# Two steps of a scan round in another order: TensorE's transposes ahead of the up projections, VectorE's sum of the exponentials behind its sum of the scores

## The chip, the cores and the metric

One Trainium2 chip, of which the kernel uses one core. The metric is the device time of one execution in microseconds (us). A measurement of this kernel can tell a change of about 0.3% from none.

## What is computed

The input x has 2 x 4096 tokens of 256 channels, all in float32. After a layer norm, the result is x plus two branches: a log-step scan whose step is a small attention over four lanes of each token, and a mixture of 2 shared and 16 routed experts (gelu, top 4 of 16).

```python
def _combine(left, right, W):
    q = left.reshape(B, T, LANES, hd)
    k = right.reshape(B, T, LANES, hd)
    v = ((left + right) @ W).reshape(B, T, LANES, hd)
    scores = jnp.einsum('btld,btmd->btlm', q, k) * hd ** (-0.5)
    att = jax.nn.softmax(scores, axis=-1)
    z = jnp.einsum('btlm,btmd->btld', att, v)
    z = _rms_norm(z) / denom
    return left + z.reshape(B, T, C)
...
    d = 1
    while d < T:
        shifted = jnp.concatenate([ident, x[:, :-d]], axis=1)
        x = _combine(shifted, x, W)
        d *= 2
...
    up_r = jnp.einsum('th,reh->tre', xt, routed_up)
    act = jax.nn.gelu(up_r, approximate=False) * gate[:, :, None]
    routed = jnp.einsum('tre,rhe->th', act, routed_down)
...
    x = x + attention_branch(xn) + experts(xn)
```

The change touches the stage that runs the scan (12 doubling steps) with the experts mixed into it.

## The kernel before

The tokens lie in 16 chunks of 512. A first stage (to about 272 us of the trace) loads and turns weights, forms the orthogonal matrix of the scan, normalises, and makes the router's gates. The last stage (from about 3180 us) multiplies the branches, projects and stores. Between them is the scan stage: 12 steps of 16 chunks, 192 **rounds**, written as a loop of 16 **bodies** of 12 rounds (u = 0 to 11), the last body outside the loop. Each engine has its own `a_round` (TensorE from L821, ScalarE from L909, VectorE from L1062, GpSimd before them), and the engines are held together by semaphores alone. The order of the work on an engine is the order in which `a_round` calls its helpers; no scheduler moves anything.

In round u the engines work on different chunks of the pipeline. A chunk that is "n ahead" is the one whose own round comes n rounds later.

- **GpSimd (POOL)**: for the chunk four ahead it adds left and right side (`both`, L701) once VectorE has made the products of the chunk three ahead, and forms `rel` (L710); for the round's own chunk it writes the new state (`X`, L718), and for the next the inverse rms (`r_rms`, L692), which waits for ScalarE's squares.
- **TensorE (PE)**: the `down` projections of two experts (L817), `first_lane` (L764), the second half of the transposes three ahead (`turn(i, u + 3, 1)`, L756), `other_lanes` (L771), `values` two ahead (L782), the `up` projections of two experts (L804), and the first half of the transposes four ahead (`turn(i, u + 4, 0)`, L756). A half is four 128x128 transposes of `both` into the PSUM bank `T_BANK`, of which there is one. `up` waits until the expert two before it has left its bank, that is, for VectorE's `gate_hidden` (L1050).
- **ScalarE (ACT)**: `exp` two ahead (L872) and the gelus of the experts of the round before (L906), exp first in odd rounds and gelus first in even ones, so that one table load a round is enough; the copy of the transposes' second half (L858), twelve score sums (`sum_scores`, L866), sixteen scalings of the own chunk (`scale`, L893), the copy of the first half of the transposes four ahead (L858), and sixteen squares of the next chunk (`square`, L886).
- **VectorE (DVE)**: `weigh` (L1014, two instructions), `largest` (L977), `add_first` (L1028), `add_pairs` (L1036), `shift` (L982), `add_lanes` (L1043), the products for ScalarE and its own (L947), `sum_exps` (L987), `sum_scores` (L969), the gates of the experts of the round before (L1050), `invert_sums` (L991) and `take_shares` (L996). `shift` feeds ScalarE's exp, and `sum_exps` of the same round waits for it. GpSimd's `rel` waits for `take_shares`.

The experts are spread over rounds 0 to 9: one up projection in rounds 0 and 5, two in the others, none in 10 and 11. VectorE's gates come one round later, `down` two rounds later. In rounds 0, 1 and 11 VectorE has no gate to compute.

```python
def sum_exps(i, u):
    dve.wait_ge(score_exp, UNROLL * i + u + 1)
...
def turn(i, u, h):
    if h == 0:
        pe.wait_ge(both_ready, n + 1)
    wait_past(pe, both_copied, 2 * n + h)
...
def up(i, e):
    if e >= 2 + N_SHARED:
        pe.wait_ge(gated_ready, N_ROUTED * i + e - 2 - N_SHARED + 1 + GATES)
```

Of the kernel before, what the change touches and what calls it, by code (L numbers as in the profile page):

```python
# [47 lines left out]
UNROLL = STEPS * CHUNKS // BODIES  # L48
# [8 lines left out]
def build(nc, x, w_up, w_v, w_proj, identity, w_scan_raw, shared_up, shared_down, routed_up, routed_down,  # L57
          router_w, out):
    with ExitStack() as ctx:
# [518 lines left out]
        def experts_of(u):  # L578

            return range(u * N_EXP // EXPERT_ROUNDS, (u + 1) * N_EXP // EXPERT_ROUNDS) if 0 <= u < EXPERT_ROUNDS else range(0)  # L580
# [21 lines left out]
        def wait_past(eng, semaphore, count):  # L602

            if not isinstance(count, int) or count > 0:
                eng.wait_ge(semaphore, count)
# [9 lines left out]
        with nc.Block() as block:  # L615
# [131 lines left out]
            def _(pe):  # L747
                def turn(i, u, h):

                    n = UNROLL * i + u  # L750
# [3 lines that stand above are left out]
                    for k in range(KC):  # L754
                        for t in range(2):
                            mm = pe.transpose(ps[T_BANK][:, (2 * k + t) * P:(2 * k + t + 1) * P],  # L756
                                              both[:, 2 * h + t, k * P:(k + 1) * P], ident[:, :])
                    mm.then_inc(both_turned, 1)

                def first_lane(i, u):  # L760

                    wait_past(pe, z_pe_copied, UNROLL * i + u)
                    for k in range(KC):
                        pe.matmul(z_pe, both_t[u % 3][:, k, PE_TILE * P:(PE_TILE + 1) * P],  # L764
                                  w_scan[:, k, 0:HD].unsqueeze(1).broadcast_to([P, LANES, HD]), start=(k == 0), stop=False)

                def other_lanes(i, u):

                    pe.wait_ge(mixed_ready, UNROLL * i + u + 1)
                    for m in range(MD):  # L770
                        mm = pe.matmul(z_pe, ident[:, :], mixed[:, PE_TILE, :, m * HD:(m + 1) * HD],  # L771
                                       start=False, stop=(m == MD - 1))
                    mm.then_inc(z_pe_ready, 1)

                def values(i, u):

                    n = UNROLL * i + u
                    pe.wait_ge(both_copied, 2 * n + 2)
                    wait_past(pe, v_free, n)
                    for t in range(G):  # L780
                        for k in range(KC):
                            mm = pe.matmul(ps[V_BANKS[t // 2]][:, (t % 2) * C:(t % 2 + 1) * C],  # L782
                                           both_t[u % 3][:, k, t * P:(t + 1) * P], w_scan[:, k, :],
                                           start=(k == 0), stop=(k == KC - 1))
                    mm.then_inc(v_ready, 1)

                def token_values(i):

                    pe.wait_ge(xt_loaded, 16 * i + 16)
                    for t in range(G):  # L790
                        for k in range(KC):
                            mm = pe.matmul(ps[H[t // 2]][:, (t % 2) * C:(t % 2 + 1) * C], exp_xt[:, k, t * P:(t + 1) * P],
                                           v_t[:, k, :], start=(k == 0), stop=(k == KC - 1))
                    mm.then_inc(v_formed, 1)

                def up(i, e):
                    if e == 0:
                        pe.wait_ge(v_copied, i + 1)
                    if 2 <= e < 2 + N_SHARED:
                        pe.wait_ge(hidden_ready, N_EXP * i + e - 1)  # L800
                    if e >= 2 + N_SHARED:
                        pe.wait_ge(gated_ready, N_ROUTED * i + e - 2 - N_SHARED + 1 + GATES)
                    for k in range(KC):
                        mm = pe.matmul(ps[H[e % 2]][:, :], up_t[:, e, k, :], exp_xt[:, k, :],  # L804
                                       start=(k == 0), stop=(k == KC - 1))
                    mm.then_inc(up_ready, 1)

                def down(i, e):
                    if e < N_SHARED:
                        pe.wait_ge(hidden_ready, i * N_EXP + e + 1)  # L810
                    else:
                        pe.wait_ge(gated_ready, i * N_ROUTED + e - N_SHARED + 1 + GATES)
                    if e == 0:
                        pe.wait_ge(part_ready, i + 1)
                    for t in range(G):

                        mm = pe.matmul(ps[Y[t // 2]][:, (t % 2) * C:(t % 2 + 1) * C], hidden_of(e)[:, t * P:(t + 1) * P],  # L817
                                       down_t[:, e, :], start=(e == 0 and t % 2 == 0), stop=(e == N_EXP - 1),
                                       skip_group_check=True)
                    if e == N_EXP - 1:  # L820
                        mm.then_inc(y_ready, 1)  # L821

                def a_round(i, u, last):
                    for e in experts_of(u - 2):
                        down(i, e)
                    if not last or u + 1 < UNROLL:
                        first_lane(i, u + 1)
                    if not last or u + 3 < UNROLL:
                        turn(i, u + 3, 1)
                    if not last or u + 1 < UNROLL:  # L830
                        other_lanes(i, u + 1)
                    if not last or u + 2 < UNROLL:
                        values(i, u + 2)
                    if u == 0:
                        token_values(i)
                    for e in experts_of(u):
                        up(i, e)
                    if not last or u + 4 < UNROLL:
                        turn(i, u + 4, 0)

                pe.sem_inc(both_turned, 2)
                pe.wait_ge(w_split, 1)
# [99 lines left out]
            def _(dve):  # L942
# [15 lines left out]
                def products_for_dve(i, u, last=False):  # L958
                    n = UNROLL * i + u
                    if u == 1 and isinstance(i, int) and not last:  # L960
                        dve.wait_ge(score_raw, n)
                    else:
                        wait_past(dve, z_ready, n - 1)
                    products(prod, 0, G - ACT_TILES, u).then_inc(prod_ready, 1)

                def sum_scores(i, u):
                    n = UNROLL * i + u
                    dve.wait_ge(prod_ready, n + 1)
                    nc.vector.tensor_reduce(score[u % 2][:, 0:DVE_ROWS, 1:LANES],  # L969
                                            prod[:, 0:DVE_ROWS * MD, :].rearrange("p (a m) d -> p a m d", m=MD),  # L970
                                            AX_X, ALU.add).then_inc(score_raw, 1)

                def largest(i, u):
                    n = UNROLL * i + u
                    dve.wait_ge(score_raw, n + 1)
                    dve.wait_ge(score_act, n + 1)
                    nc.vector.tensor_reduce(s_max[u % 2][:, :], score[u % 2][:, :, :], AX_X, ALU.max).then_inc(score_max, 1)  # L977
# [84 lines left out]
                def a_round(i, u, last):  # L1062
                    mixes, shifts, scores = (not last or u + ahead < UNROLL for ahead in (1, 2, 3))
                    if mixes:
                        weigh(i, u + 1, last)
                    if shifts:
                        largest(i, u + 2)
                    if mixes:
                        add_first(i, u + 1)
                        add_pairs(i, u + 1)  # L1070
                    if shifts:
                        shift(i, u + 2)
                    if mixes:
                        add_lanes(i, u + 1)
                    if scores:
                        products_for_act(i, u + 3)
                        products_for_dve(i, u + 3, last)
                    if shifts:
                        sum_exps(i, u + 2)
                    if scores:  # L1080
                        sum_scores(i, u + 3)
                    for e in experts_of(u - 1):
                        if e >= N_SHARED:
                            gate_hidden(i, e)
                    if shifts:
                        invert_sums(i, u + 2)
                        take_shares(i, u + 2)
                    if u == UNROLL - 1:
                        add_experts(i)
# [172 lines left out]
```

## Time and profile before

| what | value |
|---|---|
| runs of the kernel before | 3305.52, 3315.47 (median), 3316.34 us |
| profiled execution | 3302.74 us, span of its trace 3300.9 us |
| busy, share of the span | PE 85%, DVE 90%, ACT 83%, POOL 59% |
| slices of the span that the scan fills | DVE 9 tenths or more, ACT 8 to 9, PE 8 to 9, POOL 6 |
| mean granted TensorE clock | 0.938 |
| ACT idle before copying transposes (L858), whole span | 190.7 us, ended by PE's transposes L756 |
| DVE idle before the sum of the exponentials (L987), whole span | 88.2 us, 44 times, at most 3.2 us, ended by ACT's exp |
| DMA | 111 GB/s in the mean |

The busy row says that in the scan three engines are near full at once, so that the shares alone do not tell which of them paces it; for that one body of the loop is taken and its idle time listed engine by engine. Of a busy engine, the time of an instruction is not always work: an instruction that has started can stand still, and shows then as a long one.

### The profile page before, as it was taken

The page shows a single profiled execution, that of the slowest core. Times are in us where ns is not written, and L with a number is a line of the kernel's source. Part 1 is how long each engine was busy: PE and PEld are TensorE (multiplying, and loading weights), DVE is VectorE, ACT ScalarE, POOL GpSimd, SP SyncE. Part 2 cuts the span into 40 slices and gives each one's busy share as a digit, 9 for nine tenths or more (in the row PEclk, how much of TensorE's full clock was granted, in tenths as well). Part 3 has the DMA queues.
Part 4 walks back from the last instruction along what each step waited for, and adds up shares of the span by engine and source line. Part 5 has one row for each costly group of instructions (what it writes and reads, how often), then busy time and mean ns, then how long its engine had stood idle before and what let it go on. Part 6 is the DMA issues. An engine that isn't in the chain of part 4 may idle for free. (4 is left out here: it accounts for less than half of the span.)

```text
span 3300.9 us, 58140 instructions
## 1 busy us (share of the span) xinstructions
PE 2815.0 (85%) x11920; PEld 2128.4 (64%) x11920; DVE 2972.7 (90%) x3609; ACT 2753.6 (83%) x15215; POOL 1960.3 (59%) x813
## 2 busy tenths in 40 slices
PE   6996888888888888888898988898988889888877
PEld 5884666666666666666665666666666666666656
DVE  4776999999999999999999999999999999999942
ACT  1223999999999999999898999999998989999961
POOL 0002666766666666666666666666666666666643
PEclk9998999999999999999898999999999989999989
DMA  5553334342434343333434343333333343333326
GB/s 157 156 156 78 106 91 123 91 132 82 125 92 116 104 109 105 104 107 87 124 86 125 90 115 108 100 113 98 107 97 112 93 119 95 109 109 99 106 80 236
DMA packets 129328, 366.56 MB, mean 111 GB/s; under 512 B 19760, under 2 KB 24128, under 8 KB 129088
## 3 DMA queue, kind: packets, MB, share of 16 engines
q1 hardware_dynamic: 123968, 347.17, 37.1%
q10 hardware_dynamic: 5120, 17.30, 1.3%
q14 instruction: 226, 1.85, 0.2%
q8 instruction: 14, 0.23, 0.0%
HBM read 216.02 MB, written 148.37 MB: 110 GB/s over the span
## 5 line engine op out<-in xcount | busy, mean ns | idle before, releaser
L692 POOL TENSOR_TENSOR r_rms<-ms,neg_half 128x16 f32<-128x16 f32 x192 | 680.6, 3545 | 590.9 <-ACT z_sq L886 583.7
L804 PE MATMUL ps<-exp_xt,up_t 128*128 128x512 f32 x1152 | 623.0, 683 | 235.7 <-DVE hidden L1050 194.0
L893 ACT ACTIVATE z<-z,r_rms 128x64 f32<-128x64 f32 x3072 | 753.0, 338 | 5.6 <-POOL r_rms L692 5.6
L886 ACT ACTIVATE z_sq<-z 128x65 bf16<-128x65 f32 x3072 | 740.6, 252 | 0.0
L782 PE MATMUL ps<-w_scan,both_t 128*128 128x256 f32 x3072 | 703.7, 383 | 0.7 <-ACT both_t L858 0.7
L1014 DVE TENSOR_TENSOR prod<-ps,s_exp 128x1536 f32<-128x1536 f32 x384 | 656.9, 1752 | 13.2 <-PE ps L782 7.2
L782 PEld LDWEIGHTS ps<-w_scan,both_t 128*128 128x128 f32 x3072 | 592.1, 193 | 84.7 <-ACT both_t L858 1.1
L886 ACT ACTIVATION_READ_ACCUMULATOR z_sq<-z 128x1 f32 x3072 | 599.7, 195 | 0.0
L804 PEld LDWEIGHTS ps<-exp_xt,up_t 128*128 128x128 f32 x1152 | 236.2, 216 | 537.6 <-DVE hidden L1050 258.6
L866 ACT ACTIVATE prod_act<-prod_act 128x64 f32<-128x64 f32 x2304 | 553.1, 248 | 10.7 <-DVE prod_act L947 10.7
L817 PE MATMUL ps<-down_t,hidden 128*128 128x256 f32 x2304 | 525.3, 380 | 0.0
L718 POOL TENSOR_TENSOR X<-left,z 128x1024 f32 (+1 forms) x192 | 427.0, 2224 | 147.8 <-ACT z L893 138.6
L701 POOL TENSOR_TENSOR both<-left,X 128x1024 f32<-128x1024 f32 x192 | 452.5, 2357 | 97.0 <-DVE prod L947 48.3
L947 DVE TENSOR_TENSOR prod<-left,rel 128x2304 f32<-128x2304 f32 x192 | 494.2, 2574 | 0.0
L969 DVE TENSOR_REDUCE score<-prod 128x36 f32<-128x2304 f32 x192 | 487.6, 2540 | 0.1
L817 PEld LDWEIGHTS ps<-down_t,hidden 128*128 128x128 f32 x2304 | 426.9, 191 | 52.6 <-issue 1.0
L710 POOL TENSOR_TENSOR rel<-X 128x768 f32 (+1 forms) x192 | 348.7, 1816 | 177.1 <-DVE s_exp L996 169.5
L866 ACT ACTIVATION_READ_ACCUMULATOR prod_act<-prod_act 128x1 f32 x2304 | 444.7, 193 | 0.0
L858 ACT COPY both_t<-ps 128x512 f32<-128x512 f32 x384 | 222.7, 580 | 191.2 <-PE ps L756 190.7
L756 PEld LDWEIGHTS ps<-ident,both 128*128 128x128 f32 x1536 | 200.9, 149 | 222.4 <-issue 196.4
L756 PE MATMUL ps<-ident,both 128*128 128x128 f32 x1536 | 249.1, 288 | 91.6 <-POOL both L701 86.1
L771 PE MATMUL ps<-prod,ident 128*128 128x256 f32 x1152 | 303.5, 403 | 10.8 <-DVE prod L1014 10.8
(115 smaller groups left out, 3429.1 us busy)
## 6 DMA issues: line engine op xcount, KB each, us to landing
state<-X SPq DMA_DIRECT2D x404, 256.0 KB, 3.2
left<-state SPq DMA_DIRECT2D x384, 256.0 KB, 3.8
gate_all<-gate_dram SPq DMA_DIRECT2D x256, 256.0 KB, 4.2
xb<-in_L_attn_x_dram SPq DMA_DIRECT2D x16, 512.0 KB, 3.6
state<-ident_rows SPq DMA_DIRECT2D x16, 512.0 KB, 4.2
xnt_dram<-xn_t ACTq DMA_DIRECT2D x16, 512.0 KB, 3.6
exp_xt<-xnt_dram SPq DMA_DIRECT2D x16, 512.0 KB, 4.4
v_dram<-exp_x SPq DMA_DIRECT2D x16, 512.0 KB, 4.6
```

The costliest lines, as they stand in the source:

```text
L692: pool.tensor_tensor(r_rms[u % 2][:, :], ms[u % 2][:, :], neg_half[:, :], ALU.pow).then_inc(rms_ready, 1)
L701: pool.tensor_tensor(both[:, :, :], left[u % LEFTS][:, :, :], x_chunk(at), ALU.add).then_inc(both_ready, 1)
L756: mm = pe.transpose(ps[T_BANK][:, (2 * k + t) * P:(2 * k + t + 1) * P], both[:, 2 * h + t, k * P:(k + 1) * P], ident[:, :])
L782: mm = pe.matmul(ps[V_BANKS[t // 2]][:, (t % 2) * C:(t % 2 + 1) * C], both_t[u % 3][:, k, t * P:(t + 1) * P], w_scan[:, k, :], start=(k == ...
L804: mm = pe.matmul(ps[H[e % 2]][:, :], up_t[:, e, k, :], exp_xt[:, k, :], start=(k == 0), stop=(k == KC - 1))
L817: mm = pe.matmul(ps[Y[t // 2]][:, (t % 2) * C:(t % 2 + 1) * C], hidden_of(e)[:, t * P:(t + 1) * P], down_t[:, e, :], start=(e == 0 and t % ...
L866: ins = nc.scalar.activation(o, o, ACT.Copy, accum_out=score[u % 2][:, DVE_ROWS + j // MD, 1 + j % MD:2 + j % MD])
L886: ins = nc.scalar.activation(z_sq[:, j, :], z[u % 2][:, j, :], ACT.Square, scale=(1 + j % LANES) * HD ** -0.5, accum_out=ms[u % 2][:, j:j ...
L893: ins = nc.scalar.activation(z[u % 2][:, j, 0:HD], z[u % 2][:, j, 0:HD], ACT.Copy, scale=r_rms[u % 2][:, j:j + 1])
L947: return nc.vector.tensor_tensor(o[:, 0:count * LANES * MD, :].rearrange("p (t l m) d -> p t l m d", t=count, l=LANES), q.broadcast_to([P, ...
L969: nc.vector.tensor_reduce(score[u % 2][:, 0:DVE_ROWS, 1:LANES], prod[:, 0:DVE_ROWS * MD, :].rearrange("p (a m) d -> p a m d", m=MD), AX_X, ...
L1014: ins = nc.vector.tensor_tensor(mixed[:, h * G // 2:(h + 1) * G // 2, :, :].rearrange("p t l (m d) -> p t l m d", m=MD), v.broadcast_to([P ...
```

## The change

Two pairs of calls trade places. On TensorE the first half of the transposes four ahead is issued in front of the round's up projections instead of behind them. On VectorE the sum of the exponentials is issued behind the sum of the scores instead of ahead of it.

```diff
                         values(i, u + 2)
                     if u == 0:
                         token_values(i)
+                    if not last or u + 4 < UNROLL:
+                        turn(i, u + 4, 0)
                     for e in experts_of(u):
                         up(i, e)
-                    if not last or u + 4 < UNROLL:
-                        turn(i, u + 4, 0)
...
                         products_for_dve(i, u + 3, last)
+                    if scores:
+                        sum_scores(i, u + 3)
                     if shifts:
                         sum_exps(i, u + 2)
-                    if scores:
-                        sum_scores(i, u + 3)
                     for e in experts_of(u - 1):
```

TensorE in a round with two experts, before (ps0 is the bank of the transposes, ps2 and ps3 hold the values, ps4 and ps5 the experts' hidden units, REGISTER_ALU computes what a wait compares with; the trace shows two records for each of the 512 and 256 wide matmuls listed here):

```order
L782 MATMUL ps3<-w_scan,both_t0 128x256 x4
L802 REGISTER_ALU
L804 MATMUL ps5<-exp_xt,up_t 128x512 x2
L802 REGISTER_ALU
L804 MATMUL ps4<-exp_xt,up_t 128x512 x2
L752 REGISTER_ALU
L605 REGISTER_ALU
L756 MATMUL ps0<-ident,both 128x128 x4
L817 MATMUL ps6<-down_t,hidden2 128x256 x2
```

and the same place now:

```order
L782 MATMUL ps3<-w_scan,both_t0 128x256 x4
L752 REGISTER_ALU
L605 REGISTER_ALU
L756 MATMUL ps0<-ident,both 128x128 x4
L802 REGISTER_ALU
L804 MATMUL ps5<-exp_xt,up_t 128x512 x2
L802 REGISTER_ALU
L804 MATMUL ps4<-exp_xt,up_t 128x512 x2
L817 MATMUL ps6<-down_t,hidden2 128x256 x2
```

The four transposes and their two waits stand between the values and the up projections; the down projections of the next round follow the up projections directly.

VectorE in a round with gates, before (s_sum0 is the sum of the exponentials two ahead, score1 the scores three ahead):

```order
L947 TENSOR_TENSOR prod<-left1,rel 128x2304
L987 TENSOR_REDUCE s_sum0<-s_exp0 128x16
L969 TENSOR_REDUCE score1<-prod 128x12x3
L1049 REGISTER_ALU
L1050 TENSOR_TENSOR hidden2<-ps5,gate_all3 128x512
```

and now:

```order
L947 TENSOR_TENSOR prod<-left1,rel 128x2304
L969 TENSOR_REDUCE score1<-prod 128x12x3
L987 TENSOR_REDUCE s_sum0<-s_exp0 128x16
L1049 REGISTER_ALU
L1050 TENSOR_TENSOR hidden2<-ps5,gate_all3 128x512
```

The sum of the scores now comes directly behind the products that it reads. In a round without gates the sum of the exponentials now comes directly ahead of the reciprocal that reads it:

```order
 L947 TENSOR_TENSOR prod<-left,rel 128x2304
-L987 TENSOR_REDUCE s_sum<-s_exp 128x16
-L969 TENSOR_REDUCE score<-prod 128x12x3
+L969 TENSOR_REDUCE score<-prod 128x12x3
+L987 TENSOR_REDUCE s_sum<-s_exp 128x16
 L991 RECIPROCAL s_inv<-s_sum 128x16
 L996 TENSOR_TENSOR s_exp<-s_exp,s_inv 128x16x3
```

Nothing else moves: the other engines' instructions and all DMA transfers stand as before.

## Rows read from the trace of the kernel before

**Rows 1.** Windows: one steady body, then 15 bodies; columns are engines, clock, DMA.

```profile
core 0: us, PE busy (x) PEld busy (x) DVE busy (x) ACT busy (x) POOL busy (x), PEclk, DMA share, GB/s
1389.66:1570.53 180.87, 157.16 (x641) 116.64 (x640) 173.73 (x187) 167.31 (x943) 119.44 (x49) 0.93 0.37 105
316.81:3017.82 2701.01, 2341.59 (x9603) 1740.94 (x9600) 2606.94 (x2791) 2505.67 (x14097) 1785.26 (x718) 0.94 0.37 105
```

**Rows 2.** Waits in that body: total us, times, longest.

```profile
ACT both_t L858 <- PE ps L756: 11.4, 6, 4.0
...
DVE s_sum L987 <- ACT s_exp L872: 6.3, 3, 3.2
...
ACT s_exp L872 <- DVE s_exp L982: 1.3, 1, 1.3
...
ACT prod_act L866 <- DVE prod_act L947: 0.5, 1, 0.5
```

**Rows 3.** Timeline of PE, rounds 7 to 9 of a body: start, duration.

```profile
1507.88 6.50 PE L804 MATMUL ps<-exp_xt,up_t 128*128 128x512 f32 x8 [3.42 <-DVE hidden L1050]
1514.21 0.60 PE L756 MATMUL ps<-ident,both 128*128 128x128 f32 x4
...
1525.42 3.70 PE L804 MATMUL ps<-exp_xt,up_t 128*128 128x512 f32 x8 [1.11 <-DVE hidden L1050]
...
1540.08 3.70 PE L804 MATMUL ps<-exp_xt,up_t 128*128 128x512 f32 x8 [1.01 <-DVE hidden L1050]
```

**Rows 4.** Timeline of ACT, the same rounds.

```profile
1507.37 3.93 ACT L893 ACTIVATE z<-z,r_rms 128x64 f32<-128x64 f32 x16
1514.85 0.59 ACT L858 COPY both_t<-ps 128x512 f32<-128x512 f32 x1 [3.54 <-PE ps L756]
...
1521.80 0.26 ACT L872 ACTIVATE s_exp<-s_exp 128x64 f32<-128x64 f32 x1
...
1535.74 1.07 ACT L906 ACTIVATE ps<-ps 128x512 f32<-128x512 f32 x2
```

**Rows 5.** Timeline of DVE, rounds 7 to 10.

```profile
1508.61 0.21 DVE L996 TENSOR_TENSOR s_exp<-s_exp,s_inv 128x48 f32<-128x48 f32 x1
...
1522.09 0.22 DVE L987 TENSOR_REDUCE s_sum<-s_exp 128x16 f32<-128x64 f32 x1 [3.19 <-ACT s_exp L872]
...
1534.28 2.55 DVE L947 TENSOR_TENSOR prod<-left,rel 128x2304 f32<-128x2304 f32 x1
1536.75 0.21 DVE L987 TENSOR_REDUCE s_sum<-s_exp 128x16 f32<-128x64 f32 x1
1536.88 2.54 DVE L969 TENSOR_REDUCE score<-prod 128x36 f32<-128x2304 f32 x1
...
1540.81 1.17 DVE L996 TENSOR_TENSOR s_exp<-s_exp,s_inv 128x48 f32<-128x48 f32 x1
...
1546.41 0.95 DVE L1036 TENSOR_TENSOR prod<-prod 128x768 f32<-128x768 f32 x1
...
1549.23 2.58 DVE L947 TENSOR_TENSOR prod<-left,rel 128x2304 f32<-128x2304 f32 x1
```

**Rows 6.** Timeline of POOL, the same stretch.

```profile
1505.38 2.35 POOL L701 TENSOR_TENSOR both<-left,X 128x1024 f32<-128x1024 f32 x1 [0.48 <-issue]
...
1534.36 5.23 POOL L692 TENSOR_TENSOR r_rms<-ms,neg_half 128x16 f32<-128x16 f32 x1 [2.76 <-ACT z_sq L886]
1539.57 2.35 POOL L701 TENSOR_TENSOR both<-left,X 128x1024 f32<-128x1024 f32 x1
...
1549.02 3.06 POOL L692 TENSOR_TENSOR r_rms<-ms,neg_half 128x16 f32<-128x16 f32 x1 [2.67 <-ACT z_sq L886]
```

**Rows 7.** Timeline of DVE in the scan's prologue, where L969 follows L947 directly.

```profile
290.58 2.55 DVE L947 TENSOR_TENSOR prod<-left,rel 128x2304 f32<-128x2304 f32 x1
293.17 2.55 DVE L969 TENSOR_REDUCE score<-prod 128x36 f32<-128x2304 f32 x1
```

**Rows 8.** Groups by line and shape of DVE in the body of rows 1.

```profile
L1036 DVE TENSOR_TENSOR prod<-prod 128x768 f32<-128x768 f32 x12 | 15.0, 1248 | 0.0
...
L996 DVE TENSOR_TENSOR s_exp<-s_exp,s_inv 128x48 f32<-128x48 f32 x12 | 7.0, 581 | 0.4
```

## The prediction, made before the changed kernel ran

> **What bounds the kernel now.** I read the windows first: they show that all is decided in the scan, whose first 15 bodies take 2701.0 us, 180.07 us each, and that a body repeats, so that one of 180.87 us can stand for most of them [rows 1]. In that body VectorE is busy for 173.7 us and ScalarE for 167.3, TensorE for 157.2: two engines near full, a third not far off. Then the waits of that body [rows 2]. ScalarE loses 13.2 us, of which 11.4 go to one thing: its copy of the first transposes four ahead waits for TensorE. VectorE loses 6.3, all of it to ScalarE's exp. So each of the two is held by the next: TensorE by being late with transposes holds ScalarE, and ScalarE by being late with its exp holds VectorE.
>
> The timelines show why. TensorE's transposes come behind the up projections, which wait for VectorE's gate (3.42 us) and then take 6.50 us; so they start at 1514.21 [rows 3]. ScalarE had ended its scalings at 1507.37 + 3.93 = 1511.30 and stood for 3.54 us [rows 4]. The data were there long before: `both` was ready at 1505.38 + 2.35 = 1507.73 [rows 6]. The 3.54 us come back a round later: the exp ends at 1522.06, and VectorE, which was at its sum of the exponentials 3.19 us earlier, goes on at 1522.09 [rows 4, 5].
>
> A second loss lies inside VectorE's busy time. `take_shares` takes 0.21 us when nothing disturbs it and 1.17 us when `both` runs on GpSimd beside it (1539.57 to 1541.92; `take_shares` ends at 1541.98) [rows 5, 6]. Over the body it takes 581 ns in the mean instead of 209, and `add_pairs` 1248 instead of 950 [rows 5, 8]: 12 x 0.372 + 12 x 0.298 = 8.0 us of standing still that shows as work. `both` runs that late because `r_rms` in front of it took 5.23 us: it arrived at 1534.36, just behind the start of VectorE's products, and ended after them. A round later it came at 1549.02, just ahead of the products, and took 3.06 [rows 5, 6]. `r_rms` comes when ScalarE's squares are done. So these stretches too hang on how far ScalarE lags.
>
> **The change part by part.**
>
> The transposes ahead of the up projections. No instruction is added. In the round above they could run at 1507.73 and end by 1508.33 at 0.60 us, or about 1508.9 at half the clock (six tenths doubled), against ScalarE's arrival at 1511.30: the 3.54 us go, with some 2.4 to spare. I take all 11.4 us of the body away from ScalarE. What is late next: the up projections now stand behind the wait for `both`. In round 9 they began at 1540.08 while `both` landed at 1541.92; with the transposes they would begin 2.4 us later [rows 3, 6]. What waits for them is a gelu of the next round, and the projections that ended at 1529.12 were used at 1535.74, 6.6 us later [rows 3, 4]. So I cost this delay at nothing; the cover is that slack, and TensorE's 23.7 idle us in a body (180.87 - 157.16). Where the delay outgrew it, the gelu, and behind it the gate, would come late by the difference.
>
> The sum of the exponentials behind the sum of the scores. VectorE reaches it 2.54 us later, so a wait of 3.19 shrinks to 0.65 by itself. The price: before, the sum of the exponentials filled the time in which the scores' sum waits for its own products. In the prologue, where nothing stands between, the scores start at 293.17, 0.04 us behind the end of the products [rows 7]; in a round they start 0.05 behind that end (1536.88 against 1536.83) although the other instruction lies between [rows 5]. So the scores do not start earlier, and the step of the moved instruction, 1536.88 - 1536.75 = 0.13 us, is now paid in full. In the three rounds without gates the reciprocal comes directly behind the sum that it reads, and pays the same bubble again; no row has that pair in a round, so I bound it between 0 and a second 0.13 and take about 0.12, as in the prologue. Per body: 9 x 0.13 + 3 x 0.25 = 1.9 us, or 30 us over 16 bodies if VectorE paces.
>
> The two gains are not added: both remove the same wait of VectorE. I make two accounts of a body instead.
>
> - ScalarE: 180.87 - 11.4 = **169.5 us**. The waits for `shift` and for the products, 1.8 us together, stay.
> - VectorE with its stretches as they are: 180.87 - 6.3 + 1.9 = **176.5 us**. Without the two stretches: 168.5.
>
> The slower engine decides. With the old stretches VectorE does, but they shrink as ScalarE's lag does: its lag falls by up to 3.5 us, and 1 us is enough to bring an `r_rms` like that of 1534.36 ahead of the products. If ScalarE falls behind again, the stretches return and slow VectorE until it has caught up. So the two should settle near ScalarE's account; I take half a microsecond more, 170.0. That is 10.07 us less than the mean body, 151 for 15 bodies. The last body, outside the loop, thins out towards its end; I take 7 for it. Sum: -158 us against the profiled execution's 3302.7 us, which gives 3145. That execution is 0.4% under the median of the runs, 3315.5, from which the same share gives 3157. I predict **3150 us**.
>
> One price is weighed against a rule here. `r_rms` ran from 1549.02 to 1552.08, and VectorE's products, which began inside it, took 2.58 us against 2.55 elsewhere [rows 5, 6]: a running `r_rms` does not stop them, so that it costs VectorE nothing to come earlier. The Trainium skill, SBUF — State Buffer, section SBUF: two separate sides, says that GpSimd and VectorE share a pair of ports under an exclusive lock, held for a whole instruction. For `both` against `take_shares` the trace agrees with that; for `r_rms` it does not, and the sum goes by the trace. What the rule would make of it stands with the rivals.
>
> **The rivals.**
>
> *VectorE paces, stretches stay.* The lag falls too little, or `both` meets `take_shares` in other rounds. For it: near balance of the two accounts. Against it: round 10 runs without this stretch, by a lead of 0.2 us over the products. 176.5 us a body: 15 x 3.6 + 3 = 57 us less, 3246.
>
> *The wait only changes its name.* TensorE's transposes wait for `both`, and `both` lands as late as ScalarE wants them. In round 7 it landed 3.6 us ahead of that; it would have to slip by more than 3 us in most rounds. Then ScalarE keeps its waits, VectorE keeps what the move of its own sum spares, less its price and what ScalarE's unchanged pace takes back: within 0.3%, some 3310.
>
> *TensorE at half its clock, slower.* Behind an idle stretch of 3.42 us the eight records of the up projections took 6.50 us, behind 1.11 us they took 3.70 [rows 3], which is the step from 2.4 to 1.2 GHz. Now four transposes stand alone between two waits, ahead of the batch. If the waits push most of eight batches that run fast today to the lower level, each costs 2.8 us: 157.2 + 22.4 = 179.6 us busy, and with only a third of today's 23.7 idle us left, 187: 6 more a body, some 3400. The point from which it decides is that `both` lands over 3 us behind the end of the values in most rounds. Against it: in rounds 8 and 9 the gaps were 1.11 and 1.01 us, and both batches ran in 3.70 [rows 3]. The Trainium skill, Perfetto Trace Analysis, section Matmul Optimizations, asks for matmuls back to back in batches, because the engine scales its power with use; that rule speaks against this change.
>
> *`r_rms` stops the products.* If a `r_rms` that starts ahead of the products held VectorE to its end, each would cost 3.06 - 0.21 = 2.85 us; with half of a body's twelve newly ahead, 168.5 + 17.1 = 185.6 us, 4.7 more than now, some 3375. Against it stands the row at 1549.23. This is the lock rule named above, taken to the letter.
>
> **How the numbers follow.** Near ScalarE's account: 0.64. VectorE with old stretches: 0.20. Only another name: 0.05. TensorE slower: 0.05. `r_rms` as a stop: 0.01. Faster than the forecast, at 168 us a body, where ScalarE's remaining waits go too: 15 x 12.07 + 8 = 189 less, 3114: 0.05. About 0.3% is what a measurement of this kernel can tell from no change, so faster 0.89, same 0.05, slower 0.06. The range runs from 3115 to 3250, from the last case to the rival in which VectorE paces, and leaves out the three cases without a gain.
>
> **What would show it.** In the profile after, ScalarE's wait in front of the copy of the transposes (190.7 us over the span before) should fall below 40, VectorE's wait for the exp (88.2) below 20. The mean of `take_shares` should fall towards 300 ns and that of `add_pairs` towards 1050; a body should take about 170 us with ScalarE busy for 167 of it. Each sum of the scores should start 0.04 us behind its products. I am wrong if ScalarE still waits for transposes, if the stretches keep their 8 us, or if the granted clock falls clearly below 0.93.

## The result and the profile after

The changed kernel takes 3127.15 us in the median (3125.64 to 3129.89), the kernel before in the same series 3310.49 (3302.6 to 3316.34). The ratio is 0.9449, with a 95% interval from 0.9423 to 0.9474: 5.5% faster. The profiled execution took 3125.64 us, its span is 3123.8 us.

The windows of the kernel after, the 15 bodies and one of them (columns as in [rows 1]):

```profile
317.15:2851.66 2534.51, 2260.60 (x9604) 1709.07 (x9604) 2514.88 (x2791) 2495.52 (x14098) 1752.20 (x719) 0.97 0.39 112
...
1330.94:1499.90 168.96, 148.48 (x640) 112.98 (x640) 167.65 (x188) 166.72 (x943) 117.14 (x49) 0.98 0.40 112
```

Against [rows 1] the 15 bodies are 166.5 us shorter, 168.97 us each instead of 180.07; the rest of the span gives 10.6 more. In the body shown ScalarE has as much work as before (166.7 us against 167.3) and is now idle for 2.2 us. VectorE's busy time has fallen by 6.1 us a body although no instruction of it is gone and the move of its sum costs it time: what fell is the standing still.

The waits of the same 15 bodies:

```profile
PE ps L756 <- POOL both L701: 235.6, 167, 3.8
...
ACT s_exp L872 <- DVE s_exp L982: 20.8, 15, 3.6
...
ACT prod_act L866 <- DVE prod_act L947: 12.3, 15, 1.1
...
ACT both_t L858 <- PE ps L756: 2.8, 1, 2.8
```

ScalarE's wait for the transposes, 11.4 us in one body of [rows 2], is 2.8 us in fifteen. VectorE's wait for the exp is not listed any more. What is left of ScalarE's waits, for `shift` and for the products, it has once a body. TensorE now waits for `both` in front of the transposes, 15.7 us a body, and for VectorE's gates not at all.

The groups of VectorE in these bodies (busy us and mean ns behind the bar), which answer to [rows 8]:

```profile
L1036 DVE TENSOR_TENSOR prod<-prod 128x768 f32<-128x768 f32 x180 | 209.9, 1166 | 0.0
...
L982 DVE TENSOR_TENSOR s_exp<-score,s_max 128x64 f32<-128x64 f32 x180 | 38.8, 216 | 0.0
L996 DVE TENSOR_TENSOR s_exp<-s_exp,s_inv 128x48 f32<-128x48 f32 x180 | 38.2, 212 | 6.2
```

`take_shares` (L996) takes 212 ns, which is its bare time; `add_pairs` (L1036), which takes 948 ns where nothing holds it (the kernel with GpSimd's scaling below), keeps a part of its stretch, 12 x (1166 - 948) ns = 2.6 us a body.

The same rounds 7 and 8 of a body as in [rows 3 to 6], on the timelines of PE, ACT, DVE and POOL:

```profile
1441.59 0.65 PE L756 MATMUL ps<-ident,both 128*128 128x128 f32 x4 [1.76 <-POOL both L701]
1442.08 3.60 PE L804 MATMUL ps<-exp_xt,up_t 128*128 128x512 f32 x8
...
1455.99 0.65 PE L756 MATMUL ps<-ident,both 128*128 128x128 f32 x4 [0.80 <-POOL both L701]
1456.48 3.60 PE L804 MATMUL ps<-exp_xt,up_t 128*128 128x512 f32 x8
```

```profile
1441.10 3.92 ACT L893 ACTIVATE z<-z,r_rms 128x64 f32<-128x64 f32 x16
1444.92 0.57 ACT L858 COPY both_t<-ps 128x512 f32<-128x512 f32 x1
```

```profile
1435.79 2.57 DVE L947 TENSOR_TENSOR prod<-left,rel 128x2304 f32<-128x2304 f32 x1
1438.40 2.55 DVE L969 TENSOR_REDUCE score<-prod 128x36 f32<-128x2304 f32 x1
1440.87 0.21 DVE L987 TENSOR_REDUCE s_sum<-s_exp 128x16 f32<-128x64 f32 x1
...
1442.46 0.21 DVE L996 TENSOR_TENSOR s_exp<-s_exp,s_inv 128x48 f32<-128x48 f32 x1
...
1447.10 1.10 DVE L1036 TENSOR_TENSOR prod<-prod 128x768 f32<-128x768 f32 x1
```

```profile
1435.40 3.24 POOL L692 TENSOR_TENSOR r_rms<-ms,neg_half 128x16 f32<-128x16 f32 x1 [2.29 <-ACT z_sq L886]
1439.11 2.35 POOL L701 TENSOR_TENSOR both<-left,X 128x1024 f32<-128x1024 f32 x1 [0.48 <-issue]
...
1445.20 2.18 POOL L718 TENSOR_TENSOR X<-left,z 128x1024 f32 x1 [0.41 <-ACT z L893]
```

Read in the order in which it happens: `r_rms` starts at 1435.40, just ahead of VectorE's products, so that `both` is done at 1441.46. The transposes follow at once and end at 1442.24, 2.7 us before ScalarE, which ends its scalings at 1445.02, wants them; its copy has no idle time in front. `take_shares` starts a microsecond after `both` has ended and takes 0.21 us. The up projections behind the transposes took 3.60 us; in [rows 3] the same ones took 6.50 behind an idle stretch (granted clock 1.00 here, 0.56 there). The one stretch left is the last row of VectorE: `X` runs until 1447.38, and `add_pairs`, which starts inside it at 1447.10, takes 1.10 us instead of 0.95.

### The profile page after: what moved, and what is told of

Same layout as the page of the kernel before. It is cut to its first block and busy times, and to the rows that moved or that the text cites. A ratio compares the mean times of both kernels' runs of the same rounds, so it can differ in the third digit from the quotient of the medians.

```text
span 3123.8 us, 58140 instructions
## 1 busy us (share of the span) xinstructions
PE 2725.4 (87%) x11920; PEld 2089.5 (67%) x11920; DVE 2875.8 (92%) x3609; ACT 2742.7 (88%) x15215; POOL 1928.1 (62%) x813
## 3 DMA queue, kind: packets, MB, share of 16 engines
q14 instruction: 227, 1.85, 0.2%
## 5 line engine op out<-in xcount | busy, mean ns | idle before, releaser
L692 POOL TENSOR_TENSOR r_rms<-ms,neg_half 128x16 f32<-128x16 f32 x192 | 654.8, 3411 | 418.7 <-ACT z_sq L886 418.7
L886 ACT ACTIVATION_READ_ACCUMULATOR z_sq<-z 128x1 f32 x3072 | 611.1, 199 | 0.0
L804 PE MATMUL ps<-exp_xt,up_t 128*128 128x512 f32 x1152 | 549.8, 620 | 23.1 <-ACT exp_x L900 21.8
L817 PEld LDWEIGHTS ps<-down_t,hidden 128*128 128x128 f32 x2304 | 436.6, 190 | 120.2 <-issue 68.9
L969 DVE TENSOR_REDUCE score<-prod 128x36 f32<-128x2304 f32 x192 | 490.2, 2553 | 6.6
L947 DVE TENSOR_TENSOR prod<-left,rel 128x2304 f32<-128x2304 f32 x192 | 495.9, 2583 | 0.0
L718 POOL TENSOR_TENSOR X<-left,z 128x1024 f32 (+1 forms) x192 | 418.7, 2181 | 97.6 <-ACT z L893 89.9
L756 PEld LDWEIGHTS ps<-ident,both 128*128 128x128 f32 x1536 | 185.3, 146 | 357.1 <-issue 319.7
L804 PEld LDWEIGHTS ps<-exp_xt,up_t 128*128 128x128 f32 x1152 | 215.7, 199 | 244.4 <-issue 216.1
L771 PE MATMUL ps<-prod,ident 128*128 128x256 f32 x1152 | 296.1, 395 | 9.2 <-DVE prod L1014 9.2
```

The source lines that it names most:

```text
L692: pool.tensor_tensor(r_rms[u % 2][:, :], ms[u % 2][:, :], neg_half[:, :], ALU.pow).then_inc(rms_ready, 1)
L886: ins = nc.scalar.activation(z_sq[:, j, :], z[u % 2][:, j, :], ACT.Square, scale=(1 + j % LANES) * HD ** -0.5, accum_out=ms[u % 2][:, j:j ...
L947: return nc.vector.tensor_tensor(o[:, 0:count * LANES * MD, :].rearrange("p (t l m) d -> p t l m d", t=count, l=LANES), q.broadcast_to([P, ...
```

## The experiments

Each run was compared with the kernel before on the same chip; the kernel after stands at 0.945 on that scale. "A body" is the mean of the first 15 bodies, from one window over them divided by 15, as for 168.97 above.

**The change again.** No edit.

> The changed kernel again, on the chip of the next three, so that they can be compared with it: 3125 to 3130 us, a steady body of 168.96 us.

3126.96 us, ratio 0.9457 (0.9431 to 0.9482).

**The transposes alone.** The sum of the exponentials is put back:

```diff
-                    if scores:
-                        sum_scores(i, u + 3)
                     if shifts:
                         sum_exps(i, u + 2)
+                    if scores:
+                        sum_scores(i, u + 3)
```

> Only the transposes move; VectorE's sum of the exponentials stands ahead of the scores as before. One chain (my theory): late transposes make ScalarE late, and its lag makes both VectorE's wait for the exp and the stretched instructions. Then this edit alone gives all of the gain: take_shares near 212 ns, VectorE's wait for the exp under 1 us a body (the exp ends at 9.85 us of a round at the latest, the sum stands at 9.67), and without the sum's price of 1.9 us a body between 3095 and 3130 us. Two remedies (rival): each edit removes a part of its own; then VectorE waits again 3 us or more a body for the exp, and the time is 3160 us or more.

3126.85 us, ratio 0.9456 (0.9431 to 0.9481), a body of 168.96 us: the time of the whole change to within a microsecond. VectorE's wait for the exp is not in the list. The groups of VectorE in the 15 bodies tell where the 1.9 us went that the sum no longer costs:

```profile
L1036 DVE TENSOR_TENSOR prod<-prod 128x768 f32<-128x768 f32 x180 | 229.4, 1274 | 0.0
L996 DVE TENSOR_TENSOR s_exp<-s_exp,s_inv 128x48 f32<-128x48 f32 x180 | 47.3, 263 | 6.2
```

`add_pairs` stands still 12 x 0.108 = 1.3 us a body longer than in the whole change and `take_shares` 12 x 0.051 = 0.6, together 1.9. For `take_shares` I had expected 212 ns; it takes 263. So the transposes alone make the gain, and what VectorE saves it gives back in stretches.

**The sum alone.** The transposes are put back behind the up projections:

```diff
-                    if not last or u + 4 < UNROLL:
-                        turn(i, u + 4, 0)
                     for e in experts_of(u):
                         up(i, e)
+                    if not last or u + 4 < UNROLL:
+                        turn(i, u + 4, 0)
```

> Only VectorE's sum moves; the transposes stay behind the up projections. One chain: ScalarE's wait for the transposes stays at about 11 us a body, the stretches of take_shares, add_pairs and shift stay at 8 to 10 us, VectorE loses only its wait for the exp (6.3) and pays 1.9: a body of 176 to 179 us, 3240 to 3290 us. Two remedies: with the wait gone VectorE gains at least half of the whole change, 3210 us or less.

3335.46 us (3326.6 to 3342.13), ratio 1.0088 (1.0058 to 1.0119): slower than before, a miss for both theories. The 15 bodies, their waits and two groups of VectorE:

```profile
318.34:3051.38 2733.04, 2373.17 (x9604) 1760.42 (x9604) 2654.02 (x2791) 2503.55 (x14098) 1779.43 (x718) 0.93 0.37 103
```

```profile
PE ps L804 <- DVE hidden L1050: 203.8, 89, 4.2
ACT both_t L858 <- PE ps L756: 192.4, 73, 4.3
...
DVE z L1043 <- POOL X L718: 28.4, 11, 4.0
...
DVE s_sum L987 <- ACT s_exp L872: 16.0, 19, 1.0
```

```profile
L996 DVE TENSOR_TENSOR s_exp<-s_exp,s_inv 128x48 f32<-128x48 f32 x180 | 116.8, 649 | 6.1
L982 DVE TENSOR_TENSOR s_exp<-score,s_max 128x64 f32<-128x64 f32 x180 | 78.4, 436 | 0.0
```

The edit does what it is for: VectorE's wait for the exp is down to 16.0 us, from 82.2 in the 15 bodies before. But VectorE is not earlier for it. It now waits for the new state instead (28.4) and longer for the values (21.0 against 6.1), and `take_shares` and `shift` stand still longer (649 and 436 ns, against 589 and 349 in the 15 bodies before). ScalarE's wait for the transposes is 12.8 us a body instead of 10.8, which is what the body has become longer by, 2.1 us. A wait of VectorE was not what held the round; taken away, it came back under other names, and the price of the move came on top. Why the transposes came later still is not settled by a run. The trace shows, ahead of them, TensorE waiting longer for the gates (203.8 us against 183.5 over the 15 bodies) and longer up projections (607.5 against 584.7), at a clock of 0.93 in place of 0.94.

**The transposes between the two up projections.**

```diff
-                    if not last or u + 4 < UNROLL:
-                        turn(i, u + 4, 0)
-                    for e in experts_of(u):
+                    for e in experts_of(u)[:1]:
+                        up(i, e)
+                    if not last or u + 4 < UNROLL:
+                        turn(i, u + 4, 0)
+                    for e in experts_of(u)[1:]:
                         up(i, e)
```

> A dose of the first edit: the transposes stand between the two up projections of a round (behind the only one where there is one), the sum as in the changed kernel. One chain: the transposes start one up projection (1.85 us at the full clock) later than in the changed kernel; ScalarE, which there had 2 to 3 us to spare, then hardly waits in the rounds with two, but up to 3 us in round 0: 3135 to 3180 us. If any place ahead of the last up projection is as good, 3127 us; if the gain were the sum's, 3127 us too.

3208.91 us, ratio 0.9701 (0.9674 to 0.9729), a body of 174.20: between the two, and dearer than I expected. The wait of ScalarE stands between, too, 77.7 us over 15 bodies, 5.2 each:

```profile
ACT both_t L860 <- PE ps L756: 77.7, 35, 4.7
```

Before, it was 10.8 us a body, after 0.2; the bodies take 180.07, 174.20 and 168.97 us. Each microsecond of that wait costs about one of the body: 5.9 for 5.6 and 5.2 for 5.0. My error was to count one up projection at 1.85 us. Of the 77.7 us, 56.6 are 15 waits of 2.5 to 4.7 us, one a body, in round 0. There the only up projection waits for ScalarE's own copy of the token values (L902), and ScalarE's next step, the copy of the transposes, waits for the projection and for the transposes behind it:

```profile
1376.94 3.78 PE L804 MATMUL ps<-exp_xt,up_t 128*128 128x512 f32 x4 [2.98 <-ACT exp_x L902]
1380.51 1.06 PE L756 MATMUL ps<-ident,both 128*128 128x128 f32 x4
```

```profile
1375.84 1.04 ACT L902 COPY exp_x<-ps 128x512 f32<-128x512 f32 x2
1381.61 0.58 ACT L860 COPY both_t<-ps 128x512 f32<-128x512 f32 x1 [4.72 <-PE ps L756]
```

The projection took twice the 1.85 us, at a granted clock of 0.50. Another 14.9 us are 15 waits in round 7, behind a first projection that had itself waited for a gate (3.60 us in the body shown).

**Less of ScalarE, of VectorE, of both.** Three cuts tell who paces the changed kernel. The first leaves out 2 of ScalarE's 16 scalings of a round, the second a quarter of VectorE's sums of the scores, the third both:

```diff
-                    for j in range(GL):
+                    for j in range(2, GL):
                         ins = nc.scalar.activation(z[u % 2][:, j, 0:HD], z[u % 2][:, j, 0:HD], ACT.Copy, scale=r_rms[u % 2][:, j:j + 1])
...
-                                            prod[:, 0:DVE_ROWS * MD, :].rearrange("p (a m) d -> p a m d", m=MD),
+                                            prod[:, 0:DVE_ROWS * MD, 0:48].rearrange("p (a m) d -> p a m d", m=MD),
```

> The changed kernel with 2 of ScalarE's 16 scalings of a round left out (two lanes of one tile stay unscaled): 0.49 us less of ScalarE a round, 5.9 a body. ScalarE paces (my theory now: VectorE is slowed to ScalarE's pace through the stretches of add_pairs, 2.6 us a body): the stretches go, and VectorE's bare work stays, a body of 166 to 167 us, 3080 to 3100 us. VectorE paces (rival): no change, 3120 to 3132 us.

3094.29 us, ratio 0.9352 (0.9332 to 0.9373), a body of 167.09 us. VectorE's stretch is nearly gone, and its bare work decides:

```profile
L1036 DVE TENSOR_TENSOR prod<-prod 128x768 f32<-128x768 f32 x180 | 176.5, 980 | 0.0
```

> The changed kernel with VectorE's sum of the scores over 48 of the 64 channels of a head (the other 16 left out of the scores): some 0.6 us less of VectorE a round, 7 a body. ScalarE paces: a body of at least 167.5 us, the stretches of add_pairs grow from 2.6 us, 3100 to 3130 us. VectorE paces: 162 us a body, 3010 to 3030 us.

3128.05 us, ratio 0.945 (0.9429 to 0.9471), a body of 169.03: nothing. The sums take 7.2 us a body less, and 7.1 of that is there again in the stretches of two instructions:

```profile
L1036 DVE TENSOR_TENSOR prod<-prod 128x768 f32<-128x768 f32 x180 | 288.3, 1602 | 0.0
L996 DVE TENSOR_TENSOR s_exp<-s_exp,s_inv 128x48 f32<-128x48 f32 x180 | 65.9, 366 | 6.1
```

> Both cuts together. ScalarE paces and VectorE is next, close behind: neither cut alone gives its size, both together give 5 to 6 us a body, 3020 to 3050 us. VectorE paces: as with its own cut alone, 3010 to 3030 us, with no more from ScalarE's.

3041.4 us, ratio 0.9191 (0.9171 to 0.9211), a body of 163.71. VectorE's cut, worth nothing alone, is worth 3.4 us a body behind ScalarE's. So ScalarE paces the changed kernel, and VectorE is 2 us behind it.

**A complete kernel with less of ScalarE.** The transposes moved, the sum as before, and one of the four tiles scaled by GpSimd behind `both`:

```diff
+                def scale_tile(i, u):
+                    pool.wait_ge(rms_ready, UNROLL * i + u + 1)
+                    o = z[u % 2][:, 0:LANES, 0:HD]
+                    pool.tensor_tensor(o, o, r_rms[u % 2][:, 0:LANES].unsqueeze(2).broadcast_to([P, LANES, HD]),
+                                       ALU.mult).then_inc(tile_scaled, 1)
...
                     pool.wait_ge(z_scaled, n + 1)
+                    pool.wait_ge(tile_scaled, n + 1)
...
                         add_sides(i, u + 4)
+                    scale_tile(i, u)
...
-                    for j in range(GL):
+                    for j in range(LANES, GL):
```

> A complete kernel: only the transposes move (the sum stands as before), and GpSimd scales one of the four tiles in the gap behind `both`, which takes four of ScalarE's 16 scalings, 0.98 us a round, 11.8 a body. If ScalarE paces, it stops to, and VectorE's bare work decides, 164 us a body plus what the new GpSimd instruction stretches: 3060 to 3120 us. If VectorE paces already, the extra GpSimd work can only stretch it: 3127 us or more.

3069.7 us, ratio 0.9271 (0.925 to 0.9293), a body of 165.66: faster than both kernels. VectorE is idle for 1.1 us of a body, ScalarE for 9.4. VectorE paces, as the next two runs show too. `add_pairs` takes its bare 948 ns, but `take_shares` keeps a stretch of 12 x (307 - 209) ns = 1.2 us a body, so that a stretch is not always a lead:

```profile
L1045 DVE TENSOR_TENSOR prod<-prod 128x768 f32<-128x768 f32 x180 | 170.6, 948 | 0.0
L1005 DVE TENSOR_TENSOR s_exp<-s_exp,s_inv 128x48 f32<-128x48 f32 x180 | 55.2, 307 | 6.2
```

**The same with the sum moved.** Here the sum's price must show:

```diff
-                    if shifts:
-                        sum_exps(i, u + 2)
                     if scores:
                         sum_scores(i, u + 3)
+                    if shifts:
+                        sum_exps(i, u + 2)
```

> The kernel in which GpSimd scales a tile, with VectorE's sum of the exponentials behind the scores as in the change. There VectorE paces, so the price of the sum's move must show, which the changed kernel hid: 1.9 us a body more (9 x 0.13 + 3 x 0.25), 167 to 168 us a body, 3095 to 3105 us against 3070. If the move is free wherever it stands: 3065 to 3075 us.

3096.19 us, ratio 0.9356 (0.9336 to 0.9375), a body of 167.27, 1.6 us more: the price is real where VectorE paces. Two other things moved with it: `take_shares`, later now, stands still 12 x 0.074 = 0.9 us a body less, and VectorE's wait for the values grows from 9.9 to 17.9 us over the 15 bodies, 0.5 a body. That leaves 1.6 + 0.9 - 0.5 = 2.0 us for the price.

```profile
L1005 DVE TENSOR_TENSOR s_exp<-s_exp,s_inv 128x48 f32<-128x48 f32 x180 | 42.0, 233 | 6.2
```

**The reciprocal ahead of the last gate**, in the kernel with GpSimd's scaling:

```diff
-                    for e in experts_of(u - 1):
-                        if e >= N_SHARED:
-                            gate_hidden(i, e)
+                    gated = [e for e in experts_of(u - 1) if e >= N_SHARED]
+                    for e in gated[:-1]:
+                        gate_hidden(i, e)
                     if shifts:
                         invert_sums(i, u + 2)
+                    for e in gated[-1:]:
+                        gate_hidden(i, e)
+                    if shifts:
                         take_shares(i, u + 2)
```

> The kernel in which GpSimd scales a tile, with VectorE's reciprocal ahead of the last gate of the round, so that take_shares no longer stands directly behind the reciprocal that it reads. If each such adjacency costs VectorE about 0.12 us and VectorE paces: 9 x 0.12 = 1.1 us a body less, some 3050 us. If the adjacency is not what the 0.12 us are: 3065 to 3075 us.

3045.29 us, ratio 0.9201 (0.9184 to 0.9219), a body of 164.21: 1.45 us less, where I had expected 1.1. It is the fastest complete kernel of the study, 2.6% faster than the change (3127.15).

**GpSimd's scaling without the transposes' move.**

```diff
-                    if not last or u + 4 < UNROLL:
-                        turn(i, u + 4, 0)
                     for e in experts_of(u):
                         up(i, e)
+                    if not last or u + 4 < UNROLL:
+                        turn(i, u + 4, 0)
```

> The kernel before, with the transposes behind the up projections, but GpSimd scaling a tile: ScalarE has 11.8 us a body less to do. If the late transposes pace the kernel before (my theory), ScalarE only waits longer for them, 15 to 22 us a body against 10.8, and the time stays above 3230 us. If ScalarE's amount of work paced it, the cut gives at least what it gave the changed kernel and more, 3190 us or less.

3203.72 us, ratio 0.9679 (0.966 to 0.9697), a body of 173.99: between the two expectations. ScalarE's wait grew to 229.2 us, 15.3 a body, as I expected, but its busy time fell by 11.1 us a body, and only 5.0 of that became idle time, 4.5 of it this wait:

```profile
ACT both_t L867 <- PE ps L765: 229.2, 135, 5.0
```

So the late transposes were not the only pace of the kernel before: its body was ScalarE's work and its wait one after the other, and each of them could be shortened by itself.

## Why the prediction was right, and where it was off

The forecast, 3150 us, was 23 us above the result. Its main step, that late transposes hold ScalarE and that the order on TensorE makes them late, is what the runs show. Its account of VectorE is not.

- **ScalarE's account** of 169.5 us is what the body takes: 168.97. The transposes alone give it, and the cuts show that ScalarE paces. The half microsecond that I added for the balance was not needed; with 11.1 us a body off in place of 10.07, and 10.6 us in place of 7 outside the 15 bodies, the sum was mis-sized at 158 us against 177 (3302.74 less 3125.64).
- **VectorE's account** failed as a step. I took its stretches for a fixed 8.0 us that might or might not go, and its own wait for something that the sum's move would remove. The sum alone made the kernel 0.9% slower: that account has 176.5 us a body for it, and it took 182.20. In the changed kernel the stretches are no quantity of their own: they hold what VectorE is ahead. The cut of VectorE's sums filled them up, the cut of ScalarE's scalings emptied them but for 0.4 us. No run shows the rival to which I gave 0.20, old stretches at VectorE's pace; where VectorE did pace, they were 1.2 us a body and not 8.
- **The stretch of `add_pairs`** was to fall towards 1050 ns and fell from 1281 to 1166 only, for the same reason: it is how ScalarE, through GpSimd's `X`, holds VectorE to its pace. That of `shift`, which I had left out, 12 x (349 - 216) ns = 1.6 us a body before, went.
- **The price of the sum's move**, 1.9 us a body, was well sized, 1.6 net and about 2.0 by itself where VectorE paces, but cost the changed kernel nothing, since VectorE does not pace it. The gain that I expected of that edit by itself is not there either: alone it made the kernel slower, and beside the transposes it neither helps nor harms.
- **The delay of the up projections** cost nothing. They start 0.6 us behind `both`, and no gelu waited for them.
- **The rival of TensorE's clock** went the other way: the granted clock rose from 0.94 to 0.97 over the 15 bodies, and to 0.98 in the body shown. TensorE does wait between the values and the transposes, but that wait takes the place of the one ahead of the up projections: the two places together cost 256 us over the 15 bodies, where they cost 299 before. The Trainium skill, Perfetto Trace Analysis, section Matmul Optimizations, asks for matmuls back to back in batches. The trace agrees with that sentence, and not with what I made of it. The edit did not break the batches up: a round in the rows has one idle stretch now as before, and TensorE's idle time in the 15 bodies fell from 359 to 274 us while the clock rose. The gain does not follow the clock by itself: at 0.95 over the 15 bodies stand both 174.20 us (the transposes between the up projections) and 167.27 (GpSimd's scaling, the sum moved).
- **The lock.** GpSimd's `r_rms` began ahead of the products in the rows above (1435.40 to 1438.64), and these took 2.57 us. By the exclusive lock that the Trainium skill, SBUF — State Buffer, section SBUF: two separate sides, describes for a VectorE instruction with two SBUF inputs and a GpSimd instruction that reads SBUF, they should have stood until it ended; the measurement decides, and they did not. Other pairs do follow that rule: `X` against `add_pairs`, and in the prologue the same products, which began at 280.78 inside a `both` that ran until 283.05 and took 4.69 us. For how much of its 3.24 us `r_rms` reads SBUF, no row shows.

Not settled: why the transposes came still later with the sum's move alone, and why `r_rms` does not hold the products.

## What to carry to other kernels

Where two engines are both near full, look for the third that makes one of them late: an operand made in time, but issued behind work that waits for something else, can cost more than the shares of busy time suggest. A wait that an engine shows may only be where its lead is stored; taking that wait away on the engine that shows it can move it, into stretched instructions or other waits, and costs what the edit costs. To learn who paces, cut a little of each engine's work, one at a time and together.

## What the runs showed of the hardware that was not expected

A VectorE instruction that reads two operands from SBUF can hold most of an engine's lead: `add_pairs` had means of 948, 980, 1166, 1274 and 1602 ns in these kernels, one and the same instruction. In the rows above the longer one, which began inside GpSimd's `X`, ends 0.82 us behind it (1448.20 against 1447.38), and its standing still is booked as busy. VectorE's instruction that reads what the one ahead of it wrote starts 0.03 to 0.04 us behind its end (1438.40 behind 1438.36 in the rows above), while others start some 0.08 us ahead of it (1440.87 ahead of 1440.95). Putting a gate between one such pair gave 1.45 us a body, 0.16 for each of nine rounds; that is more than the 0.12 by which the two starts differ, and no run shows where the rest comes from.
